# Attention and experts on one core: another order of the work, and scores over the whole array

## The diff under test

The list of the work is made from places in time, counted in units: items stand at even places, and each other piece at a place given by a table; the list is what sorting these gives. The values of the last batch are taken in two halves of the heads, the first half while the last four units run. K is copied by ScalarE into `kz`, one copy for each head with zeros in the other head's 64 rows, so that each score matmul runs over all 128 rows, and one triangle matmul of 128 rows takes the place of two of 64. ScalarE copies five items of a unit for the marks where it copied four, and VectorE marks an item ahead of the previous one's maximum only where the two are neighbours in the list. The gate and hidden product of the experts follow each half group at once. SyncE and GpSimd follow the same list. The core of the diff:

```diff
-COPIED = [3, 5, 7, 9]
-
-LATE = [1, 10, 0]
+COPIED = [1, 4, 7, 8, 11]
...
+SPLIT = [(0, 0, 8), (1, 0, 8), (2, 0, 8), (3, 0, 4), (3, 4, 4)]
...
 def order():
...
+    timed = [((k + 0.5) / ITEMS, ("item", k)) for k in range(ITEMS * UNITS)]
+    for u in range(1, UNITS):
+        timed += [(u - 1 + AT["Q"], ("Q", u)), (u - 1 + AT["K"], ("K", u))]
+    for c in range(1, 4):
+        timed.append((AT["N"][c - 1], ("N", c)))
+    for c in range(4):
+        timed.append((AT["L"][c], ("L", c)))
+    for part in range(3):
+        timed.append((AT["route"][part], ("route", part)))
+    timed.append((AT["R"], ("R", 0)))
+    for i, (b, first, count) in enumerate(SPLIT):
+        end = PAIRS * b + first + count
+        timed.append((end + (AT["S"] if end < UNITS else 0.01), ("S", i)))
+    jobs = []
+    for i, (b, first, count) in enumerate(SPLIT):
+        start = PAIRS * b + first + count
+        pace = TAIL_PACE if start >= UNITS else 1.0 if count == PAIRS else HALF_PACE * SPLIT[i + 1][2] / 4
+        for t in range(ROWS):
+            at = start + AT["V"] + pace * t if start < UNITS else UNITS + 0.15 + pace * t
+            jobs.append((at, (ROWS * b + t, first, count)))
+    jobs.sort()
+    t_at = d_at = 0
+    for j, (at, job) in enumerate(jobs):
+        t_at = max(t_at + 0.01, at + (TAIL_T if at >= UNITS else AT["T"]))
+        d_at = max(d_at + 0.01, at + (TAIL_D if at >= UNITS else AT["D"]))
+        timed += [(at, ("V", j)), (t_at, ("T", j)), (d_at, ("D", j))]
+    for m in range(GROUPS):
+        at = MOE_AT + MOE_PACE * m
+        timed += [(at, ("X", m)), (at + AT["G"], ("G", 2 * m)), (at + AT["G2"], ("G", 2 * m + 1)), (at + AT["H"], ("H", m)), (at + AT["Y"], ("Y", m))]
+    timed.sort()
+    jobs = [job for _, job in jobs]
+    last_job = [max(j for j, job in enumerate(jobs) if job[0] // FINAL == g) for g in range(FINALS)]
+    for g in range(FINALS):
+        done = [at for at, use in timed if use == ("D", last_job[g])][0]
+        timed.append((max(FINAL_AT + FINAL_PACE * g, done + 0.02), ("F", g)))
+    timed.sort()
+    place_of = {use: n for n, (_, use) in enumerate(timed)}
+    for m in range(GROUPS):
+    return [use for _, use in timed], jobs, last_job
+
+
+AT = dict(Q=0.184, K=0.766, N=[0.010, 0.701, 0.931], L=[0.436, 0.693, 0.711, 1.011],
+          route=[1.757, 1.957, 2.157], R=2.696, S=0.132, V=0.949, T=0.301, D=0.457,
+          G=0.498, G2=0.640, H=1.146, Y=1.386)
+MOE_AT, MOE_PACE = 9.324, 1.034
+HALF_PACE, TAIL_PACE, TAIL_T, TAIL_D = 0.612, 0.257, 0.272, 0.654
+FINAL_AT, FINAL_PACE = 26.460, 1.000
+FETCH_FROM, FETCH_PACE = 322, 12
...
-        kT = sb("kT", [P, SETS, SEQ])
+        kz = sb("kz", [P, SETS, 2, SEQ])
...
+            for h in range(2):
+                other = slice((1 - h) * HDIM, (2 - h) * HDIM)
+                nc.gpsimd.memset(kz[other, :, h, :], 0.0).then_inc(zeros, 1)
...
+            def copy_qk(k, s, src):
+                if k == 0:
+                    nc.scalar.activation(qT[:, s, :], src, ACT.Copy).then_inc(qk_ready, 1)
+                    return
+                for h in range(2):
+                    d = slice(h * HDIM, (h + 1) * HDIM)
+                    ins = nc.scalar.activation(kz[d, s, h, :], src[d, :], ACT.Copy)
+                ins.then_inc(qk_ready, 1)
...
             def scores(h, s, i, at, lo, hi):
-                d = slice(h * HDIM, (h + 1) * HDIM)
-                nc.tensor.matmul(ps[:, at + lo:at + hi], kT[d, s, P * i:P * (i + 1)], qT[d, s, P * i + lo:P * i + hi],
-                                 start=True, stop=lo > 0)
-
-            def triangle(h, at):
-                d = slice(h * HDIM, (h + 1) * HDIM)
-                nc.tensor.matmul(ps[:, at:at + P], ident_bf[d, :], tri_bf[d, :], start=False, stop=False)
-                return nc.tensor.matmul(ps[:, at:at + P], swapped_ident[d, :], swapped_tri[d, :], start=False, stop=True)
+                return nc.tensor.matmul(ps[:, at + lo:at + hi], kz[:, s, h, P * i:P * (i + 1)], qT[:, s, P * i + lo:P * i + hi],
+                                        start=True, stop=lo > 0)
+
+            def triangle(at):
+                return nc.tensor.matmul(ps[:, at:at + P], ident_bf[:, :], tri_bf[:, :], start=False, stop=True)
...
-                for h, i, off in ITEM[n]:
-                    for lo, hi in ((0, min(BANK, width(i))), (BANK, width(i))):
-                        if lo < hi:
-                            scores(h, u % SETS, i, at + off, lo, hi)
-                    ins = triangle(h, at + off)
-                ins.then_inc(scores_ready, 1)
+                    pe.wait_ge(zeros, 2)
+                s = u % SETS
+                if n < 2 * BIG:
+                    (h, i, _), = ITEM[n]
+                    scores(h, s, i, at, 0, BANK)
+                    triangle(at)
+                    scores(h, s, i, at, BANK, width(i)).then_inc(scores_ready, 1)
+                else:
+                    for h, i, off in ITEM[n]:
+                        scores(h, s, i, at + off, 0, width(i))
+                    for h, i, off in ITEM[n]:
+                        ins = triangle(at + off)
+                    ins.then_inc(scores_ready, 1)
...
+                    t, first, count = JOBS[idx]
+                    for c in range(0, P * count, BANK):
+                        n = min(BANK, P * count - c)
+                        ins = nc.tensor.matmul(ps[:, at + c:at + c + n], xnT[:, P * t:P * (t + 1)],
+                                               wvd_sb[:, P * first + c:P * first + c + n], start=True, stop=True)
                     ins.then_inc(vd_ready, 1)
...
-                    late = (idx + 1) % ITEMS in LATE
-                    if not late:
+                    if idx and PLACE[kind, idx] > PLACE[kind, idx - 1] + 1:
+                        mark(idx)
+                    if PLACE.get((kind, idx + 1)) == PLACE[kind, idx] + 1:
                         mark(idx + 1)
                     mask_max(idx)
...
                     gate(idx)
-                    if idx % 2:
-                        hidden(idx - 1)
-                        hidden(idx)
+                    hidden(idx)
...
+            ahead = 0
+            for kind, idx in ORDER:
+                if kind == "S":
+                    probabilities(idx)
+                elif kind == "item" and idx >= FETCH_FROM and (idx - FETCH_FROM) % FETCH_PACE == 0 and ahead < FINALS:
+                    fetch(ahead)
+                    if ahead:
+                        weigh(ahead - 1)
+                    ahead += 1
```

More of the change, by code:

```diff
@@ L31 @@
 GROUPS = FLOW // GROUP
-MOE_UNIT = 9
 RING = 2
@@ L41 @@
 LEAD = 3
+SAVE_AT = 2
+LOAD_UNIT = 8
 FINAL = 4
@@ L53, with segment @@
 ITEM = items()
-COPIED = [3, 5, 7, 9]
-LATE = [1, 10, 0]
+COPIED = [1, 4, 7, 8, 11]
 def width(i):
     return SEQ - P * i
+SPLIT = [(0, 0, 8), (1, 0, 8), (2, 0, 8), (3, 0, 4), (3, 4, 4)]
+def segment(job):
+    t, first, count = JOBS[job]
+    return SPLIT.index((t // ROWS, first, count))
 def order():
[L69 to L124, removed]
@@ new lines, in order @@
+    timed.sort()
[6 more added lines that the diff above has]
+    place_of = {use: n for n, (_, use) in enumerate(timed)}
+    for kinds, count in (("VTD", len(jobs)), ("XHY", GROUPS)):
+        for j in range(count):
+            assert place_of[kinds[0], j] < place_of[kinds[1], j] < place_of[kinds[2], j]
@@ new lines, in order @@
+    assert place_of["N", 3] < place_of["L", 3] < place_of["route", 0] and place_of["route", 2] < place_of["R", 0] < place_of["X", 0]
+    for m in range(GROUPS):
+        assert place_of["X", m] < place_of["G", 2 * m] < place_of["G", 2 * m + 1] < place_of["H", m]
+        assert m == 0 or place_of["Y", m - 1] < place_of["G", 2 * m]
+    for kind in ("N", "L", "route", "V", "T", "D", "X", "G", "H", "Y", "F"):
+        places = [n for n, (_, use) in enumerate(timed) if use[0] == kind]
+        numbers = [timed[n][1][1] for n in places]
+        assert numbers == sorted(numbers)
@@ L133 @@
+    return [use for _, use in timed], jobs, last_job
[6 more added lines that the diff above has]
+FETCH_FROM, FETCH_PACE = 322, 12
 SLOTTED = ("item", "Q", "K", "N", "L", "R", "V", "T", "D", "X", "G", "H", "Y")
-ORDER = order()
+ORDER, JOBS, LAST_JOB = order()
@@ L135 @@
 TAKEN = [use for use in ORDER if use[0] in SLOTTED]
+PLACE = {use: n for n, use in enumerate(TAKEN)}
 def slot_of(use):
-    return TAKEN.index(use) % SLOTS
+    return PLACE[use] % SLOTS
 def program(nc, x, wq, wk, wvd, wvu, gate_w, gate_up_w, down_w, out, routed, expert_out, exps_dram):
@@ L159, in program @@
         tri_bf = sb("tri_bf", [P, P], BF16)
-        swapped_ident = sb("swapped_ident", [P, P], BF16)
-        swapped_tri = sb("swapped_tri", [P, P], BF16)
         earlier_bf = sb("earlier_bf", [P, P], BF16)
@@ L219, in program @@
         out_done = sem("out_done")
-        consts, zero_row_set, list_zero, triangles = sem("consts"), sem("zero_row_set"), sem("list_zero"), sem("triangles")
```

(107 more changed lines are left out.)

6 lines of the change are left out of this document (1 added, 5 removed).

## The program it belongs to

```python
x = inputs                                     # 4 x 1024 x 128, float32
xn = layernorm(x)
# attention with 16 heads of 64: only the diagonal of the softmax is used
Q, K = einsum('bse,ned->nbsd', xn, WQ), einsum('bse,ned->nbsd', xn, WK)
scores = triu(einsum('nbsd,nbSd->nbsS', K, Q) / sqrt(64))
scores = where(scores == 0, finfo.min, scores)
attn = softmax(scores)
v_down = einsum('nbss,nbsd->nbsd', attn, einsum('bse,ned->nbsd', xn, WV_down))
s = xn + mean(einsum('nbsd,nde->nbse', v_down, WV_up), axis=0)
# 16 experts (inner width 96), the two best of each token, silu(g) * u
out = x + s * silu(experts(xn))
```

## The kernel as it stood

| | before |
|---|---|
| median of 3 runs | 1181.31 us (1181.07 to 1189.49) |
| profiled execution | 1185.26 us, span 1183.3 us |
| TensorE matmul busy | 962.9 us (81%) |
| TensorE weight load busy | 566.1 us (48%) |
| VectorE busy | 751.4 us (63%) |
| ScalarE busy | 656.1 us (55%) |
| GpSimd busy | 201.0 us (17%) |
| mean granted TensorE clock | 0.857 of full speed |

### Its profile

One profiled execution on the slowest core, in us unless ns is written; L12 is line 12 of the kernel. 1 busy time (PEld: TensorE's weight loads), 2 busy tenths in 40 slices (PEclk: granted clock), 3 DMA queues, 4 the chain that ended last, 5 costly groups with the idle time before them and its releaser, 6 DMA issues. The chain is left out here.

```text
span 1183.3 us, 13404 instructions
## 1 busy us (share of the span) xinstructions
PE 962.9 (81%) x4289; PEld 566.1 (48%) x4290; DVE 751.4 (63%) x1607; ACT 656.1 (55%) x1319; POOL 201.0 (17%) x241
## 2 busy tenths in 40 slices
PE   4896889988887888788878887988886688888976
PEld 2553444444554545455545545544443244444555
DVE  7468788887455545555455455477775577788733
ACT  3455677776445444544454454476674576767622
POOL 1000687710000000000000000514002630060020
PEclk9677788888788868987787888699999799999789
DMA  9211022331022021021120210312111221121110
GB/s 330 79 37 36 37 66 88 101 87 55 0 72 71 1 72 54 18 72 54 19 72 1 72 54 1 84 41 63 45 46 50 69 53 37 37 81 37 37 45 18
DMA packets 117093, 67.71 MB, mean 57 GB/s; under 512 B 69408, under 2 KB 110368, under 8 KB 112672
## 3 DMA queue, kind: packets, MB, share of 16 engines
q1 hardware_dynamic: 112928, 58.47, 17.0%
q0 software_dynamic: 4096, 8.40, 2.5%
HBM read 16.52 MB, written 50.33 MB: 57 GB/s over the span
## 5 line engine op out<-in xcount | busy, mean ns | idle before, releaser
L660 PE MATMUL ps<-qT,kT 64*128 64x512 f32 (+3 forms) x1536 | 527.7, 594 | 84.5 <-DVE all_nmax L881 83.2
L606 ACT ACTIVATE ex<-masked,all_nmax 128x512 f32<-128x512 f32 (+7 forms) x512 | 392.6, 768 | 133.1 <-DVE all_nmax L881 125.6
L871 DVE TENSOR_SCALAR zero_mark<-ps 128x1024 bf16<-128x1024 f32 (+5 forms) x256 | 241.8, 954 | 289.6 <-PE ps L666 287.9
L881 DVE CUSTOM_DVE_ANT_0 masked<-ps,zero_mark 128x512 f32<-128x512 f32 (+7 forms) x512 | 370.0, 750 | 6.2 <-DVE zero_mark L871 3.3
L660 PEld LDWEIGHTS ps<-qT,kT 64*128 64x128 f32 x1536 | 225.0, 212 | 277.4 <-issue 154.9
L590 ACT ACTIVATE copied_sc<-ps 128x768 bf16<-128x768 f32 (+2 forms) x128 | 103.0, 805 | 131.4 <-PE ps L666 131.4
L871 DVE TENSOR_SCALAR zero_mark<-copied_sc 128x768 bf16<-128x768 bf16 (+2 forms) x128 | 50.7, 396 | 89.0 <-ACT copied_sc L590 88.4
L606 ACT ACTIVATION_READ_ACCUMULATOR ex<-masked,all_nmax 128x1 f32 x512 | 96.3, 188 | 0.0
L666 PE MATMUL ps<-swapped_tri,swapped_ident 64*128 64x128 bf16 x512 | 96.3, 233 | 0.0
L665 PE MATMUL ps<-tri_bf,ident_bf 64*128 64x128 bf16 x512 | 96.2, 233 | 0.0
L655 PE MATMUL ps<-xnT,wq_sb 128*128 128x512 f32 x128 | 72.3, 693 | 28.1 <-DVE all_nmax L881 27.1
(11 more groups left out here) (120 smaller groups left out, 690.2 us busy)
## 6 DMA issues: line engine op xcount, KB each, us to landing
exps_dram<-ex SPq DMA_DIRECT2D x32, 1024.0 KB, 3.9
routed_dram<-zero_row SPq DMA_DIRECT2D x1, 5120.0 KB, 26.3
xg<-routed_dram SPq DMA_DIRECT2D x10, 512.0 KB, 3.9
expert_out_dram<-shared SPq DMA_DIRECT2D x10, 512.0 KB, 3.2
x_sb<-x_dram SPq DMA_DIRECT2D x4, 512.0 KB, 5.3
out_dram<-x_sb SPq DMA_DIRECT2D x8, 256.0 KB, 2.3
gate_up_sb<-gate_up_dram SPq DMA_DIRECT2D x1, 1536.0 KB, 8.2
down_sb<-down_dram SPq DMA_DIRECT2D x1, 1024.0 KB, 8.9
```

The source lines that it names most:

```text
L606: ins = nc.scalar.activation(ex[:, s, h * SEQ + P * i:(h + 1) * SEQ], masked[:, n % MASKED, off:off + width(i)], ACT.Exp, bias=all_nmax[:, ...
L660: nc.tensor.matmul(ps[:, at + lo:at + hi], kT[d, s, P * i:P * (i + 1)], qT[d, s, P * i + lo:P * i + hi], start=True, stop=lo > 0)
L871: nc.vector.tensor_scalar(cut(zero_mark[:, n % 4, :], n, w), src, 0.0, NEG, ALU.is_equal, ALU.mult).then_inc(marked, 1)
L881: ins = nc.vector.tensor_tensor_reduce(out=masked[:, n % MASKED, off:off + width(i)], in0=place(("item", k), off, width(i)), in1=zero_mark ...
```

## A guess before measuring

The prediction took TensorE as the bound, its time inflated by a low clock and idle waits for VectorE's maxima. Its sum: 1181 - 40 - 70 - 73 - 10 + 35 = 1023 us, range 930 to 1125.

## On the chip

Faster: a run takes 19.4% less time than it did.

The changed kernel takes 953.99 us (median of 4 runs, 951.34 to 954.31) against 1181.19 us: the ratio is 0.806, with a 95% interval of 0.803 to 0.809. The profiled execution has a span of 952.1 us.

A forecast was written before the change was run, and what follows sets the result against it.

The forecast's parts named there:

- The waits: TensorE's score and projection matmuls waiting for VectorE's maxima (130.7 us) and smaller waits: the order by time takes 70 us away.
- bunching: Reason given for TensorE's waits: several pieces of other work stand side by side, VectorE starves, then holds the slots.
- The clock: TensorE's mean granted clock rises from 0.857 to about 0.93 through fewer gaps and 128-row scores, worth 73 us.
- the triangles: One of two triangle matmuls on TensorE goes; 96.3 us of busy time, largely overlapped, counted as 40 us saved.
- lost overlap: Half-array score and values' projection matmuls may overlap a little and lose it: 37 us at the old clock, counted as 30.
- The tail: End of the kernel: taking half of the last batch's values earlier shortens it by about 10 us.
- The K copies: K copied in two pieces adds about 32 ScalarE copies of 1.02 us; 5 us reach the path.
- The case against the change: Waits only move, clock stays 0.857, lost overlap and K copies reach the path: about 1211 us; slower by over 1%: 0.09.

## Afterwards

### Why the direction and the size came out, and the reasons only in part

**The main cause** of the fall from 1181 to 954 us is one rule of VectorE's queue. Before, VectorE marked the zeros of the next item ahead of taking the maximum of the one at hand (for all but three items of a unit), even where other pieces of TensorE's work stood between the two. Since every engine here works through its list in order, VectorE sat waiting for TensorE (287.9 us at the marks) with a finished item in hand, and TensorE then waited for that item's slot. The new rule marks ahead only between neighbours of the list. Put alone into the kernel before, it gives 952 us: the whole gain. TensorE's idle time falls from 220 to 102 us, its granted clock rises from 0.857 to 0.952, and its busy time falls from 963 to 845 us for the same matmuls. The rest of the change cancels out: from 952 us the places and the other rules go to 928 us, and the whole-array scores back to 954 us. The changed kernel with the old marking rule put back was not run.

**What bounds the kernel** was forecast rightly: TensorE, with idle time behind VectorE's maxima and a low clock. The changed kernel has TensorE busy for 94% of the span.

**The waits.** The prediction took 70 us off, and gave as the reason that the new places put more items between the steps of each chain and undo bunching, in which VectorE starves and then holds the slots. The idle time fell by 164 us, and the reason was wrong. The step that failed is why VectorE starved: it had a finished item in hand, and its own queue made it mark a later one first. With the whole array and the old places the kernel took 1117 us with the old rules, 993 us with the marking rule alone and 1020 us with all the new rules; with all the new rules and the experts' pieces also spread, 1023 us. The new places bring 64 us from those 1020 us, some 15 us of it from one stall of 14.5 us that goes away. What the places would bring under the old marking rule was not tried.

**The clock.** Forecast from 0.857 to 0.93, worth 73 us. It went to 0.981; the old busy time at that clock would be 962.9 x 0.857 / 0.981 = 841 us, 122 us less (an estimate). That fewer gaps and the whole array both lift it was in the main right, and each change suffices almost by itself: the whole-array form of the kernel before gave 0.964 with 184 us of idle time left, the marking rule with half-array scores 0.952. The same rise was therefore not to be had twice. "Fewer gaps" is only part of it: in nine units with experts the rule took idle TensorE time from 77 to 1.5 us and the clock from 0.82 to 1.00, but in four units without experts the clock rose as much with no less idle time (8.0 us of 96, then 9.9 us of 82).

**The whole array.** Forecast as 40 us for the triangles less 30 us for lost overlap, and a share of the clock. On the kernel before it brings 67 us. Between the profiled executions (69 us) these are 37 us less idle time and a clock worth 107 us (962.9 us of busy time would be 856 us at 0.964), against 75 us more of matmul work at that clock (930.7 - 856). Once the marking rule is in, it costs: 41 us with the old places (952 to 993 us) and 26 us in the changed kernel, which with 64-row scores and two triangles takes 928 us. Both terms were mis-sized. The busy times per column (0.895 against 0.957 ns), on which the prediction priced the overlap, hide it, since only four of a unit's twelve items hold both heads, and there two heads on two halves take 1.14 us where the whole array takes 1.98. By start-to-start times it is about 65 us. The triangles are worth about 14 us: in the items with both heads, four of 64 rows take as long as two of 128 (0.11 us from the first to the next matmul), and only in the other eight items of a unit, 256 in all, does a second triangle add about 0.055 us (0.11 us with two, 0.06 with one). These estimates leave 51 us; the busy times give 55 us more of matmul work (895.9 us, against 860.6 us that would be 841 us at the clock of 0.981 in place of 0.959). The clock gives 19 us of that back and idle time 10 us, which comes to the 26 us.

**The tail.** Forecast 10 us for taking half of the last batch's values ahead of the end. The stretch behind the last item is 9.5 us shorter for it, but the last item comes 6.6 us later; with these values taken whole the kernel needs 955.5 us, 1.5 us more and within the spread.

**The K copies** are 32 us more of ScalarE's time, as forecast (64.9 us for both pieces against 32.8 us), and TensorE waits for them once, for 1.3 us. The case against the change, in which all waits move elsewhere, the clock stays and the time is 1211 us, did not come about.

**The sum.** The forecast 1023 us is 69 us too slow. Between the two profiled executions the 231 us are: idle time 164 us less (forecast 70, and 10 for the tail), clock 122 us less (forecast 73), matmul work at that clock 55 us more (895.9 - 841; forecast 40 less for triangles, 30 more for overlap, 5 for copies). Two gains that were too small by 84 and 49 us were in part made good by a cost that was too small by 60 us. That the time lay in the range and the direction was right does not vouch for the reasons, and is in part luck: the part to which the prediction gave the saved waits was not the part that carries them.

### What to carry to other kernels

When engine A waits for B, look at once at what B waits for in the same stretch: 83 and 48 us of TensorE waits on VectorE beside 288 us of VectorE waits on TensorE came from the order of one queue: the consumer worked ahead on an item that its producer had not reached, and left a finished one lying. The repair was one condition in one loop: work ahead only where the producer has nothing else to do between the two items. And test each part of a large rewrite alone: here one rule gave 952 us, all of it 954 us, and all of it without the whole-array scores 928 us.

### What the runs showed of the hardware

Two float32 matmuls on different 64-row halves of the array ran at the same time: four instructions of 512 columns took 1.14 us, against 1.98 us on the whole array. This agrees with the Trainium skill, TensorE: Matmul & The Clock Gate, section "The mechanism", by which loads and matmuls of different row groups overlap.

Mixing shapes cost time: with half-array scores and a whole-array triangle, the triangle's weight load began 0.76 us behind the loads before it, against 0.24 to 0.33 us for 64-row triangles, and the kernel was 44 us slower with 512 matmuls fewer. The Trainium skill, TensorEngine Tiling (Array Packing), section "Key Properties", says that changing the tiling mode drains TensorE; the gap agrees with that.

The granted clock had two levels, 1.2 and 2.4 GHz, and its mean moved with two changes. With the same list and the same rules, the step from 64-row to whole-array scores lifted it from 0.857 to 0.964, with 220 us of idle time before and 184 us after. With the same 64-row scores the marking rule lifted it from 0.82 to 1.00, both in nine units with experts, where TensorE's idle time fell from 77 to 1.5 us, and in four units without, where it went from 8.0 to 9.9 us and only the longest gap got shorter (1.29 to 0.80 us). Before, TensorE ran at the lower level, busy throughout, in the 6 us behind such a gap of 1.29 us. The Trainium skill, TensorE: Matmul & The Clock Gate, section "What's actually happening", has the clock set by how busy the engine has been recently. The nine units with experts agree with that; in the four units without, the sum of the idle time does not account for the rise.
